# First stage of a modulated transformer block: the bias row in its own buffer, result stores issued by SyncE, top-k work spread over three pairs of tiles

**Profile.** How to read it: one execution, slowest core, us unless ns; L and a number is a source line. 1 busy time by engine, 2 the same in 40 slices (tenths; PEclk the granted TensorE clock), 3 DMA queues, 4 the chain that set the end, 5 groups by cost and what they waited for, 6 DMA issues and landing times.

```text
span 1260.1 us, 18387 instructions
## 1 busy us (share of the span) xinstructions
PE 1214.4 (96%) x6800; PEld 1050.8 (83%) x6800; DVE 871.6 (69%) x1171; ACT 613.3 (49%) x999; POOL 370.5 (29%) x202
## 2 busy tenths in 40 slices
PE   8799999999799999999989999999999999999997
PEld 5587887778577888888868879999999999888886
DVE  2856666667877477777775478999888888444442
ACT  3557777777362245445543344445555555422230
POOL 3310101101115233433435442222222212644442
PEclk9899999999899999999999999999999999999999
DMA  7476866688375211111023343324323140352231
GB/s 276 183 189 200 264 205 159 197 244 234 98 248 155 85 51 51 54 63 66 34 68 117 100 150 134 134 79 190 118 85 135 68 167 1 117 166 92 92 100 67
DMA packets 46184, 164.93 MB, mean 131 GB/s; under 512 B 5153, under 2 KB 5409, under 8 KB 45858
## 3 DMA queue, kind: packets, MB, share of 16 engines
q1 hardware_dynamic: 33298, 117.32, 25.8%
q0 software_dynamic: 7104, 25.69, 9.8%
q10 hardware_dynamic: 5712, 20.97, 4.4%
HBM read 126.22 MB, written 54.53 MB: 143 GB/s over the span
## 4 chain that ended last, share of the span: by engine, by line
PE 61%; DVE 8%; issue 3%; ACT 1%; DMA 0%; ACTq 0%; DVEq 0%; POOLq 0%; POOL 0%
PE psum L513 20%; PE psum L515 20%; PE psum L514 19%; PE psum L733 1%; DVE plain L2054 1%; DVE plain L1811 1%; DVE small L1809 1%; DVE split L2283 1%; DVE split L2082 1%; DVE plain L2066 1%; ACT split L1274 1%; PE psum L721 0%; PE psum L633 0%; DMA plain<-y_last,idx 0%; DVE split L2237 0%
## 5 line engine op out<-in xcount | busy, mean ns | idle before, releaser
L513 PE MATMUL psum<-split 128*128 128x256 f32 (+2 forms) x1424 | 458.3, 322 | 8.0 <-DVE split L2082 2.4
L515 PE MATMUL psum<-split 128*128 128x256 f32 (+2 forms) x1424 | 449.4, 316 | 0.0
L514 PE MATMUL psum<-split 128*128 128x256 f32 (+2 forms) x1424 | 449.4, 316 | 0.0
L513 PEld LDWEIGHTS psum<-split 128*128 128x128 f32 x1424 | 272.1, 191 | 32.6 <-issue 9.3
L515 PEld LDWEIGHTS psum<-split 128*128 128x128 f32 x1424 | 272.0, 191 | 16.8
L514 PEld LDWEIGHTS psum<-split 128*128 128x128 f32 x1424 | 272.5, 191 | 13.2
L1650 POOL TENSOR_TENSOR split<-ffn_raw,split 128x1024 fp32r<-128x1024 f32 x30 | 76.0, 2532 | 234.6 <-ACT split L1423 234.6
L1522 POOL TENSOR_TENSOR split<-plain,split 128x1024 fp32r<-128x1024 f32 x47 | 114.8, 2447 | 94.6 <-ACT split L1284 48.4
L2321 DVE TENSOR_TENSOR m_parts<-plain,m_parts 128x512 fp32r<-128x512 f32 x32 | 68.6, 2150 | 84.7 <-ACT m_parts L1452 84.7
L1530 POOL DMA_DIRECT2D out<-plain x32 | 27.9, 931 | 279.8 <-ACT plain L1109 186.3
L1423 ACT ACTIVATE split<-ffn_raw 128x1024 fp32r<-128x1024 f32 x75 | 79.1, 1056 | 59.3 <-DVE ffn_raw L2277 42.5
(11 more groups left out here) (190 smaller groups left out, 2105.7 us busy)
## 6 DMA issues: line engine op xcount, KB each, us to landing
plain<-wstream SPq DMA_DIRECT2D x60, 512.0 KB, 3.5
ffn_raw<-wstream SPq DMA_DIRECT2D x30, 1024.0 KB, 6.4
plain<-x_t SPq DMA_DIRECT2D x64, 256.0 KB, 5.1
out<-plain POOLq DMA_DIRECT2D x32, 512.0 KB, 7.9
down_raw<-wstream SPq DMA_DIRECT2D x32, 512.0 KB, 3.4
y_middle<-plain ACTq DMA_DIRECT2D x16, 512.0 KB, 6.3
y_first<-plain ACTq DMA_DIRECT2D x8, 512.0 KB, 3.8
y_last<-plain ACTq DMA_DIRECT2D x8, 512.0 KB, 4.5
```

What stands on the lines that cost most here:

```text
L513: nc.tensor.matmul(out_ap, w_hl[0], x_hl[0], start=start, stop=False, skip_group_check=True)
L514: nc.tensor.matmul(out_ap, w_hl[0], x_hl[1], start=False, stop=False, skip_group_check=True)
L515: return nc.tensor.matmul(out_ap, w_hl[1], x_hl[0], start=False, stop=stop, skip_group_check=True)
```

**Timings so far.**

- median of three runs: 1263.93 us (1262.76 to 1264.05)
- profiled execution, its own time: 1261.92 us
- its span: 1260.1 us
- TensorE matmuls (PE): 1214.4 us busy, 96%
- TensorE weight loads (PEld): 1050.8 us, 83%
- VectorE (DVE): 871.6 us, 69%
- ScalarE (ACT): 613.3 us, 49%
- GpSimd (POOL): 370.5 us, 29%
- mean granted TensorE clock: 0.988 of full speed

**Task.**

```python
# x (8, 512, 1024), cond (8, 512); D = 1024
q_emb = relu(cond @ W3 + b3)                            # (8, 1024)
y = relu(((512 * x + x.sum(1, keepdims=True)) * q_emb[:, None, :]) @ W2 + b2)
scores = y @ w_router                                   # (8, 512)
idx = sort(top_k(scores, 64))                           # 64 rows of each batch
sel = y[b, idx].reshape(512, D)
h = rms_norm(sel) * ln1_w
q, k, v = rope(h @ wq + bq), rope(h @ wk + bk), h @ wv + bv
x1 = sel + causal_attention(q, k, v) @ wo               # 16 heads, 8 key heads, 512 x 512
h2 = rms_norm(x1) * ln2_w
processed = x1 + (silu(h2 @ w_gate) * (h2 @ w_up)) @ w_down     # hidden size 4096
gate = sigmoid(scores[b, idx])
out = x + y.at[b, idx].set(gate * processed + (1 - gate) * sel)
```

**Patch.** The one-row copy of the bias moves to the buffer of the router row (`wr_row`), whose own load now waits until the last two bank seeds of batch 0 were read; these two seeds no longer wait for the broadcast bias load, and count up `one_ok`, which a later stage uses with an offset of one more. The stores of y leave ScalarE's program for SyncE's, between its loads. Rounds 1 and 2 of the early top-k stand in pair 10 behind round 0, rounds 3 to 7 in pair 11 at other places, the scan in pair 12; the three rank products stand after products 3, 5 and 6 of pair 12 (before: 2, 3 and 5), and the three index counts move behind them.

```diff
-        one_row, bias_once = junk_f32[0:1, 0:P], bias_row[0:1, :]
+        one_row = junk_f32[0:1, 0:P]
         wr_row = kib(52, 56)
+        bias_once = wr_row[0:1, :]
...
+            def y_store(s):
+                sp.wait_ge(y_relu, s + 1)
+                sp.dma_start(y_rows(s), z_tile(s)).then_inc(d_y[s % 4], 16)
...
-            sp.wait_ge(qe_mm, 1)
             sp.dma_start(bias_row, rows[0:1, :].broadcast_to([P, D])).then_inc(d_bias, 16)
+            sp.wait_ge(one_ok, 2)
             sp.dma_start(wr_row, rows[1:2, :].broadcast_to([P, D])).then_inc(d_wr, 16)
...
             for Pn in range(PAIRS):
                 b = Pn // 2 + 1
                 copy_x(b, Pn % 2)
+                if Pn == 0:
+                    for u in range(TT):
+                        y_store(u)
+                else:
+                    y_store(2 + 2 * Pn)
+                    y_store(3 + 2 * Pn)
                 if Pn == 0:
                     load_group(2, 0)
...
+            y_store(2 + 2 * PAIRS)
+            y_store(3 + 2 * PAIRS)
             load_wv(6)
             load_wv(7)
...
                     if kc == KC - 2:
                         pe.wait_ge(qe_b, KC)
-                        pe.wait_ge(d_bias, 32)
-                        for b in (6, 7):
-                            bias(b, b % 2)
+                        bias(6, 0)
+                        bias(7, 1).then_inc(one_ok, 1)
...
-                    if Pn == PAIRS - 2 and i in (2, 3, 5):
-                        spread_ranks((2, 3, 5).index(i))
+                    if Pn == PAIRS - 2 and i in (3, 5, 6):
+                        spread_ranks((3, 5, 6).index(i))
...
-                pe.wait_ge(part_11, 1 + t)
+                pe.wait_ge(part_11, 2 + t)
...
-                for side in range(2):
-                    y_store(4 + 2 * Pn + side)
...
                 dve.wait_ge(d_bias, 32)
-                dve.wait_ge(y_mm, 1)
...
                     score(3 + 2 * Pn)
+                    if top_now:
+                        top_rounds(0, (3,))
                     sum_s1(Q)
                     y_v(Pn)
                     part_lo(Q, 0)
                     sum_s3(Q)
-                    if top_now:
-                        top_rounds(0, (2,))
                     part_lo(Q, 1)
                     if top_now:
-                        top_rounds(0, (3,))
+                        top_rounds(0, (4,))
                     y_11(Pn)
                     sum_s2(Q)
                     part_lo(Q, 2)
                     if top_now:
-                        top_rounds(0, (4,))
+                        top_rounds(0, (5,))
                     sum_s4(Q)
                     part_lo(Q, 3)
-                    if top_now:
-                        top_rounds(0, (5,))
                 else:
                     sum_s1(Q)
                     if Pn > 0:
                         y_rest(Pn - 1)
                     part_lo(Q, 0)
+                    if Pn == PAIRS - 2:
+                        top_ranks(0)
...
-                    if Pn == PAIRS - 2:
-                        top_index(0, 3 + 2 * Pn)
                     score(3 + 2 * Pn)
                     sum_s4(Q)
                     part_lo(Q, 3)
                     y_11(Pn)
+                    if Pn == PAIRS - 2:
+                        top_index(0, 4 + 2 * Pn)
                 part_lo(Q, 4)
...
-                if Pn == PAIRS - 2:
-                    top_index(1, 4 + 2 * Pn)
                 if top_now:
                     top_rounds(0, (6,))
                 part_lo(Q, 5)
                 if Pn == PAIRS - 4:
                     top_rounds(0, (0,))
+                if Pn == PAIRS - 2:
+                    top_index(1, 4 + 2 * Pn)
+                part_lo(Q, 6)
+                if Pn == PAIRS - 4:
+                    top_rounds(0, (1, 2))
                 if top_now:
                     top_rounds(0, (7,))
-                part_lo(Q, 6)
-                if Pn == PAIRS - 4:
-                    top_rounds(0, (1,))
-                if top_now:
-                    top_ranks(0)
-                if Pn == PAIRS - 2:
-                    top_index(2, 4 + 2 * Pn)
...
             routed_norm(0)
+            top_index(2, 2 * PAIRS)
             routed_score(0, 2 * PAIRS)
```

More of the change, by code:

```diff
@@ L393, in load_group, with y_rows @@
                     load_xT(b, kc)
+            def y_rows(s):
+                b, j = tile_of(s)
+                dst, row = (y_first, 0) if b < 2 else (y_last, (BATCH - 2)) if b >= BATCH - 2 else (y_middle, 2)
+                return dst[bass.ds(((b - row) * TT + j) * P, P), :]
+            def y_store(s):
+                sp.wait_ge(y_relu, s + 1)
+                sp.dma_start(y_rows(s), z_tile(s)).then_inc(d_y[s % 4], 16)
             def copy_x(b, half):
@@ L537, in bias @@
             def bias(b, half):
-                nc.tensor.matmul(bank(b), one_row, bias_once[:, half * 512:half * 512 + 512], start=True, stop=False,
-                                 skip_group_check=True)
+                return nc.tensor.matmul(bank(b), one_row, bias_once[:, half * 512:half * 512 + 512], start=True, stop=False,
+                                        skip_group_check=True)
             def first_batch():
@@ L1047, in combo_hi @@
                 nc.scalar.activation(dst, src, ACT.Copy).then_inc(t_hi, 1)
[L1049 to L1056, removed]
             def first_out(s):
@@ L1066, in first_out @@
                 nc.scalar.activation(z_tile(s), pair(2 * s), ACT.Relu).then_inc(y_relu, 1)
-                y_store(s)
             def seed(Pn):
```

**Forecast.** The prediction took TensorE to bound the first stage, losing time in two stalls and smaller waits. Gains of 12 (bias row), 8 (top-k) and 3 us (stores) summed to 23 us, hence 1241 us, range 1233 to 1252.

**Effect.** The kernel now needs 1.4% less time.

The changed kernel takes 1244.82 us in the median (1243.66 to 1250.55), against 1263.99 us (1262.76 to 1266.80) for the kernel before on the same chip: 19.2 us less, a ratio of 0.9855 with a 95% interval of 0.9826 to 0.9884.

A forecast was written before the change was run, and what follows sets the result against it.

The forecast's parts named there:

- the bias row: First stage, before banks 6 and 7 are seeded: its own buffer lets TensorE go straight on, 12 us gained.
- top-k: Wait for the second rank product: 11 us lost between 326 and 346 us, 8 us of it gained back.
- the stores: ScalarE's copy ahead of VectorE's sum: no longer held by stores, 3 of 5.4 us of TensorE's waits gained.
- a new wait of about 2 us: After the bias wait: ScalarE must still copy two tiles and write two seeds before the first part of pair 0.
- The 14 us: Cost of the bias row stall: 8.5 us of wait plus 5.6 us for 24 large matmuls at half clock.
- the second stall: TensorE's 6.2 us wait for the second rank product, clock 0.50 behind it: 11 us lost in all.
- the 3 us: Taken off the second stall's gain because gathers and norm of batch pair 0 follow TensorE more closely.
- The way to the other side: SyncE: stores behind x load waits free output tiles 4 us later in 13 pairs, 1293 us; slower 0.04.

**Why the prediction was right, and which of its terms were not.**

The forecast was 1241 us (1233 to 1252), faster, as a sum of three gains: 12 us from the bias row, 8 us from top-k, 3 us from the stores. Measured were 1244.82 us, 19.2 us less than before. The total is close because the terms missed to both sides, and that is luck; the main cause is not quite the one that was forecast.

**The main cause.** The gain is two parts of nearly equal size. With the bias row's own buffer alone, the kernel took 1254.90 us for 1263.81 (8.9 us less); with the stores moved to SyncE alone, 1255.06 us (8.75 us less); with both and the old top-k order, 1247.16 us for 1264.55 (17.4 us less), which can't be told from the whole change (1244.82 and 1246.67 us): each ratio is uncertain by 0.002 to 0.003, some 3 us. The first gain is that the 8.5 us wait for the bias row is gone, with the half clock behind it; the second is that the issue of stores no longer holds ScalarE, behind which five waits of TensorE stood. The top-k part is worth 3.1 us when made alone and nothing measurable beside the other two.

**The bias row: right in mechanism, a third too large.** The prediction said that the 8.5 us wait and the half clock behind it cost 14 us, that a new wait of about 2 us ahead of pair 0 takes some back, and that 12 us remain. The wait is gone, the clock between 60 and 64 us is 1.00 for 0.50, and the fifth product of pair 0 starts 11.1 us earlier. The 14 us were 2 us too many, for the two bank seeds have to run with or without the wait. Before and after (start, duration, engine, instruction, idle before it):

```profile
58.51 3.75 PE L538 MATMUL psum<-plain 1*128 1x512 f32 x4 [8.50 <-DMA plain<-rows]
...
50.92 1.98 PE L556 MATMUL psum<-plain 1*128 1x512 f32 x4
```

From the start of the seeds to the 24th large matmul behind them TensorE took 10.7 us before and 7.3 us after, so that the low clock cost 3.5 us and not 5.6, and the stall 12.0 us. TensorE's two levels are 1.2 and 2.4 GHz, 0.50 and 1.00 in the profile. The Trainium skill, "TensorE: Matmul & The Clock Gate", section "What's actually happening", says that the clock is gated to half rate by how busy the engine has been; the trace agrees, with 0.50 behind the 8.5 us wait and 1.00 once the wait is gone. But the new wait did not come ahead of pair 0, where TensorE is busy all the time from 60 to 88 us. It came at its last product, for a sum (`y_11`) that stands on VectorE behind two score products: 4.2 us at 88.5 us with a clock of 0.57 behind it. In the kernel before TensorE came there 11 us later and waited 1.0 us. With the bias part alone the same wait was 4.6 us, and of 10.3 us at pair 0 5.2 were left at pair 1. So the step that failed is the size of the loss in the handover, forecast as 2 us and measured as 5.1 with the bias part alone: I looked at the first part of the pair and not at the last sum.

**The stores: right in mechanism, a third of their size.** The prediction took 3 of the 5.4 us of waits for the sum that follows ScalarE's copy. With the stores alone on SyncE these waits fall to 0.2 us and pairs 1 to 11 take 4.9 us less; the last two pairs take another 2.4 us less, which the prediction did not count. Its row of 1.27 us for a pair's two stores comes from a pair without such a wait. In the five pairs with one the two stores took 2.2 to 3.0 us to issue, and ScalarE stood still for 1.3 to 2.2 us until they were out. One of the five before the change, and ScalarE's waits for it from 100 to 300 us (line, released by, total us, times, longest):

```profile
226.65 3.04 ACTq L1056 DMA_DIRECT2D y_middle<-plain  x2
...
234.14 0.47 PE L513 MATMUL psum<-w_b_then_t,x_ring 128*128 128x512 f32 x1 [1.27 <-DVE plain L1768]
```

```profile
ACT plain L1030 <- issue: 8.8, 5, 2.2
```

With the stores alone on SyncE this line is gone, and ScalarE goes on to its next work as soon as relu is done. TensorE's five waits were 0.7 to 1.6 us long, four of them shorter than ScalarE's hold ahead of them, so that they were not shortened but removed. Why the stores of these pairs took longer to issue was not tried. The Trainium skill, "DMA: Bandwidth & Descriptors", section "Issuing engines are not separate DMA queues", says that issuing from another engine saves only the sequencer's time and that this is usually small beside the transfer. Here the issue of two stores, 1.27 to 3.04 us, is small beside a landing of several us (median 6.3 us for the stores of the middle batches before), but it lay on the path and was worth 8.75 us. The landing changed as well, to a median of 3.1 us with the stores alone on SyncE, so more than the sequencer's time moved here; but no wait of ScalarE or TensorE between 100 and 300 us ends with a store's landing.

**Top-k: the gain came and was given back.** The prediction counted 11 us lost in the second stall, had top-k done sooner behind TensorE's work, and took 3 us off for the gathers and the norm that follow more closely. The wait for the rank product did go, and from the fifth product of pair 11 to that of pair 12 takes 22.2 us for 29.5; the rest of the 11 us stays in a new wait of 2.0 us for VectorE's sum, with a clock of 0.85 and 0.72 behind it. But pair 12 to pair 13 takes 31.9 us for 24.7, and 33.1 in a second profile. What fails is the 3 us: the loss is 7 to 8 us.

The step behind it is that top-k is not done sooner. Counted from the start of the fifth product of pair 11, the scan starts at 16.0 us in the kernel before and at 16.1 us in the changed one; the first gather is issued at 28.2 us before, at 27.6 us in the changed kernel, and at 26.4 us with the old top-k order beside the other two parts. The index comes 14 us earlier only because TensorE reaches pair 11 13.3 us earlier; the new order lets TensorE go on without it, and the chain behind the index (gather, norm, sums on VectorE, rows for V) ends the next waits instead. TensorE now reaches the transposes 13 us after the index is written (325.9 to 338.8 us) where it was 19 us before (339.8 to 358.5 us), the gather alone lands 8.8 to 10.9 us behind its issue (7.0 before), and the last sum of pair 12 stands 4 us behind the norm. When this sum and its copy were moved ahead of the norm, the wait of 3.6 to 5.6 us fell to 1.3 us, which shows that the order on ScalarE and VectorE made it; but a wait of 2.8 us for rows that stand behind the weight loads came ahead of the V products, and the time was 1244.33 us.

From the fifth product of pair 11 to the first matmul of the V products the old order takes 64.5 us and the new one 62.1 us when it is made alone; beside the other two parts the old order takes 62.1 us and the new one 63.9 and 65.2. In these traces the new order so costs 2 to 3 us there; the times do not tell the two apart. Why the gather lands later stays open. Three weight loads start 0.35 us behind it (326.57 and 326.22 us), but with the top-k part alone three loads start 0.35 us behind it as well (342.19 and 341.84 us), and it lands in 7.4 us.

**The way to the other side** was that stores behind load waits on SyncE free the output tiles late. Between 100 and 300 us nothing of it shows: TensorE is busy 200.0 us of 200 in the changed kernel. But SyncE's order has a smaller price later, at loads that stand behind stores. The last two loads of V weights stand behind the last two stores, which wait for relu; ScalarE waits 10.3 us for them, and TensorE 1.9 us for the low part that follows. After the change:

```profile
365.78 1.27 SPq L403 DMA_DIRECT2D y_last<-plain  x2
367.10 0.95 SPq L376 DMA_DIRECT2D plain<-wstream  x2
...
381.53 0.50 PE L531 MATMUL psum<-split 128*128 128x512 f32 x1 [1.95 <-POOL split L1527]
```

This wait stands at 1.1 to 1.9 us in both profiles of the change, with the stores alone on SyncE, and with stores and bias row; it is not there before the change, nor with the bias row or the top-k part alone, nor where the sums of pair 12 were moved ahead of the norm.

**What to carry to other kernels.**

Price a stall together with the clock behind it, and then walk TensorE's program on to each later wait with the lead that it would have: the lead ends at the first engine that was only just ahead. A DMA issue is cheap beside the transfer and dear on an engine that others wait for; ask which engine in the chain has nothing else to do, and what will stand behind the issue there. Work that is moved off one wait is worth what arrives at the end of the stage: compare the traces at fixed points of the bounding engine's program, one ahead of the changed part and one behind it, not by the wait that went.

**What the runs showed that was not expected.**

The length of a wait alone does not tell whether the clock falls behind it. A wait of 2.0 us in pair 12 shows 0.85 and 0.72 in the two stretches of 4 us from its start, and a wait of 2.5 us in pair 0, in the second profile of the same kernel, was followed by 1.00; a wait of 4.2 us at that place in the first profile was followed by 0.57. Nor does the clock fall behind waits alone: in that second profile it reads 0.68 between 52 and 56 us, behind the two bank seeds, though TensorE was busy all of the 4 us; at this place the first profile reads 1.00. The executions of the changed kernel spread from 1243.6 to 1250.6 us, those of the kernel before from 1261.0 to 1267.1, nearly as far.

Nearly the same two levels of gain, 8.9 and 8.75 us, add up almost fully (17.4 us together), since they lie in different stretches. The third part, 3.1 us alone, is not seen to add to them, though the times, uncertain by some 3 us, could not show it.
